# First and last key block in one block of scores, and query evictions moved to ScalarE, in an adaLN transformer layer on eight cores

## What was changed

In quads with five blocks the scores of the last block are copied over those of the first, under the mask (`copy_predicated`, 128 columns within PSUM), and minimum, exponential, scaling, transposes and evictions run over four blocks (512 columns). The two mask matmuls of these steps go. Once in a quad, when its transposes are evicted, VectorE splits the joined block with two multiplications by 0/1 masks of 128x512 each, into the first and the fifth block of `s_pt`, and the product with the values takes five blocks as before; it comes one step later. The evictions of the query tiles go from VectorE to ScalarE, behind the exponential of the step. Left out of the diff below are the declarations: a type, the input `tmask`, its tile `s_tm` and two semaphores.

```diff
--- before.py
+++ after.py
@@ -116,6 +117,16 @@
 
 def key_blocks(qc):
     return min(qc + 1, 5)
+
+
+def score_blocks(qc):
+
+
+    return min(qc + 1, 4)
+
+
+
+JOINED = [sum(key_blocks(i % 16) == 5 for i in range(k)) for k in range(65)]
 
 
 def build():
...
@@ -406,6 +422,7 @@
     def gpsimd_program(e):
         e.dma_start(id_bf[:, :], ident).then_inc(d_k, 16)
         e.dma_start(s_mask[:, :, :], mask).then_inc(d_m, 16)
+        e.dma_start(s_tm[:, :, :], tmask).then_inc(d_m, 16)
 
         def load_ca(s):
             e.dma_start(wa[s][:, :, :], slab(wmod, CA * D + s * 512)
...
@@ -667,7 +684,7 @@
                     e.wait_ge(dt_fr[q % 2], q // 2 + 1)
                 if m == 0:
                     e.wait_ge(kb_d, 1)
-                    e.wait_ge(d_m, 16)
+                    e.wait_ge(d_m, 32)
                     e.wait_ge(ln_ea, 32)
                     e.wait_ge(ln_ed, 32)
                 elif m % 64 == 0:
...
@@ -681,22 +698,21 @@
                 n = min(nb, 4)
                 e.matmul(PSf[:, o:o + 128 * n], ql,
                          k_fm[g][:, c0 * 128:(c0 + n) * 128],
-                         start=True, stop=False, skip_group_check=True)
+                         start=True, stop=(nb == 5), skip_group_check=True)
                 if nb == 5:
-                    e.matmul(PSf[:, o + 512:o + 640], ql,
-                             k_fm[g][:, qc * 128:(qc + 1) * 128],
-                             start=True, stop=False, skip_group_check=True)
-                    e.matmul(PSf[:, o:o + 128], id_bf[:, :], s_mask[:, 0, :],
-                             start=False, stop=True, skip_group_check=True)
-                o += 128 * (nb - 1)
-                e.matmul(PSf[:, o:o + 128], id_bf[:, :], s_mask[:, 1, :],
-                         start=False, stop=True, skip_group_check=True
-                         ).then_inc(at_qk, 1)
+                    mm = e.matmul(PSf[:, o + 512:o + 640], ql,
+                                  k_fm[g][:, qc * 128:(qc + 1) * 128],
+                                  start=True, stop=True, skip_group_check=True)
+                else:
+                    o += 128 * (nb - 1)
+                    mm = e.matmul(PSf[:, o:o + 128], id_bf[:, :], s_mask[:, 1, :],
+                                  start=False, stop=True, skip_group_check=True)
+                mm.then_inc(at_qk, 1)
             if todo:
                 dense(*todo[0])
             if 2 <= m < 258:
                 it = m - 2
-                nb = key_blocks(it // 4 % 16)
+                nb = score_blocks(it // 4 % 16)
                 e.wait_ge(at_nm, it + 1)
                 if it >= 1:
                     e.wait_ge(at_te, it)
...
@@ -707,12 +723,15 @@
                 mm.then_inc(at_tr, 1)
             for part in todo[1:]:
                 dense(*part)
-            if m >= 6 and (m - 6) % 4 == 0 and m - 6 < 256:
-                k = (m - 6) // 4
+            if m >= 7 and (m - 7) % 4 == 0 and m - 7 < 256:
+                k = (m - 7) // 4
                 g, qc = k // 16, k % 16
                 nb = key_blocks(qc)
                 c0 = qc - nb + 1
-                e.wait_ge(at_te, 4 * (k + 1))
+                if nb == 5:
+                    e.wait_ge(at_sp, JOINED[k + 1])
+                else:
+                    e.wait_ge(at_te, 4 * (k + 1))
                 if k >= 1:
                     e.wait_ge(at_ae, k)
                 for b in range(nb):
...
@@ -1005,14 +1024,19 @@
             if m < 32:
                 shift(2 + m // 16, m % 16)
             if m < 256:
-                w = 128 * key_blocks(m // 4 % 16)
+                w = 128 * score_blocks(m // 4 % 16)
                 e.wait_ge(at_qk, m + 1)
+                if key_blocks(m // 4 % 16) == 5:
+                    o = m % 2 * 1024
+                    e.copy_predicated(PSf[:, o:o + 128], s_mask[:, 0, :].bitcast(U16),
+                                      PSf[:, o + 512:o + 640]).then_inc(at_jn, 1)
+                    e.wait_ge(at_jn, 4 * JOINED[m // 4] + m % 4 + 1)
                 e.tensor_reduce(negmax[:, m % 2:m % 2 + 1],
                                 PSf[:, m % 2 * 1024:m % 2 * 1024 + w], AX.X,
                                 ALU.min).then_inc(at_mx, 1)
             if 1 <= m < 257:
                 it = m - 1
-                w = 128 * key_blocks(it // 4 % 16)
+                w = 128 * score_blocks(it // 4 % 16)
                 e.wait_ge(at_ex, it + 1)
                 mark(e.reciprocal(rsum[:, it % 2:it % 2 + 1],
                                   esum[:, it % 2:it % 2 + 1]))
...
@@ -1020,8 +1044,19 @@
                 e.tensor_scalar(s_p[:, it % 3, 0:w], s_p[:, it % 3, 0:w],
                                 rsum[:, it % 2:it % 2 + 1], None,
                                 ALU.mult).then_inc(at_nm, 1)
-            if m >= 7 and (m - 7) % 4 == 0 and m - 7 < 256:
-                k = (m - 7) // 4
+            if m >= 6 and (m - 6) % 4 == 0 and m - 6 < 256:
+                k = (m - 6) // 4
+                if key_blocks(k % 16) == 5:
+                    e.wait_ge(at_te, 4 * (k + 1))
+                    p0 = s_pt[:, k % 2, 0, :, :]
+                    parts = [s_tm[:, i, :].unsqueeze(1).broadcast_to([128, 4, 128])
+                             for i in range(2)]
+                    mark(e.tensor_tensor(s_pt[:, k % 2, 4, :, :], p0, parts[0],
+                                         ALU.mult))
+                    settle()
+                    e.tensor_tensor(p0, p0, parts[1], ALU.mult).then_inc(at_sp, 1)
+            if m >= 8 and (m - 8) % 4 == 0 and m - 8 < 256:
+                k = (m - 8) // 4
                 g, qc = k // 16, k % 16
                 e.wait_ge(at_av, k + 1)
                 e.tensor_scalar(
...
@@ -1033,8 +1068,8 @@
                 if hi < 16:
                     continue
                 if tile[0] == "q":
-                    q_evict(*tile[1:])
-                elif tile[0] == "wo":
+                    continue
+                if tile[0] == "wo":
                     wo_evict(tile[1])
                 elif tile[1] == GA_:
                     ga_evict(IDX[tile], tile[2])
...
@@ -1166,7 +1201,7 @@
             if m >= 2:
                 it = m - 2
                 quad = it // 4
-                nb = key_blocks(quad % 16)
+                nb = score_blocks(quad % 16)
                 e.wait_ge(at_tr, it + 1)
                 if it % 4 == 0 and quad >= 2:
                     e.wait_ge(at_av, quad - 1)
...
@@ -1183,6 +1218,13 @@
                              AF.Exp, bias=negmax[:, m % 2:m % 2 + 1],
                              scale=-1.0,
                              accum_out=esum[:, m % 2:m % 2 + 1]).then_inc(at_ex, 1)
+            for tile, lo, hi in PLAN[m]:
+                if tile[0] == "q" and hi == 16:
+                    j, r = tile[1:]
+                    t = IDX[tile]
+                    e.wait_ge(dt_mm, t + 1)
+                    e.activation(q_fm[:, j % 2, r, :], bank(6 + t % 2), AF.Identity,
+                                 bias=0.0, scale=-QSCALE).then_inc(dt_fr[t % 2], 1)
         e.wait_ge(at_av, 64)
         for w in range(3, 64):
             if w % 4 == 3:
...
@@ -1222,13 +1264,14 @@
     mask = np.zeros((128, 2, 128), np.float32)
     mask[:, 0, :] = np.where(j > i, 0.0, BIG)
     mask[:, 1, :] = np.where(j <= i, 0.0, BIG)
-    return mask, np.eye(128, dtype=np.float32)
+    tmask = np.stack([i <= j, i > j], 1).astype(np.float32)
+    return mask, tmask, np.eye(128, dtype=np.float32)
 
 
 def kernel(**inputs):
     f32 = lambda a: np.ascontiguousarray(np.asarray(a, np.float32))
     x = f32(inputs["L0_attn_x"])
-    mask, ident = _host_consts()
+    mask, tmask, ident = _host_consts()
     cols = lambda a, n: f32(np.asarray(a, np.float32).reshape(n, 128).T)
     common = {
         "wq": f32(inputs["L0_attn_Wq"]),
```

More of the change, by code:

```diff
@@ L12 @@
 F8 = mybir.dt.float8e4
+U16 = mybir.dt.uint16
 AF = mybir.ActivationFunctionType
@@ L141, in build @@
     mask = dram("mask", [128, 2, 128], F32, "ExternalInput")
+    tmask = dram("tmask", [128, 2, 128], F32, "ExternalInput")
     yout = dram("y", [T, D], F32, "ExternalOutput")
@@ L212, in build @@
     sy = sb("sy", [128, 2, 512], BF16, O_Q + 19456)
+    s_tm = sb("s_tm", [128, 2, 128], BF16, O_Q + 22272)
     h2b = [sb("h2b0", [128, 16, 512], BF16, O_B),
@@ L292, in build @@
     at_av = sem("at_av")
+    at_jn = sem("at_jn")
+    at_sp = sem("at_sp")
     at_ae = sem("at_ae")
@@ L1246 @@
         "mask": mask,
+        "tmask": tmask,
     }
```

## What the kernel has to compute

```python
allowed = jnp.where(c < WIN, c > r, c - WIN <= r)          # WIN = 512
scores = jnp.where(allowed, q @ k.T * scale, NEG)          # 16 heads, 4 key heads, 128 wide
attn = softmax(scores)
x = x + ga * ((attn @ v) @ Wo)                             # h = layernorm(x) * (1 + ca) + sa
h = layernorm(x) * (1 + cb) + sb
x = x + gb * (down(silu(gate(h)) * up(h)))                 # fp8 weights, 2048 -> 6144 -> 2048
# sa, ca, ga, sb, cb, gb = silu(c) @ wmod
```

## Where the time went without the edit

| | before |
|---|---|
| time, median of 3 runs | 3106.7 us (3101.29 to 3555.85) |
| profiled execution | 3099.69 us, span 3098.2 us, granted clock 0.982 |
| busy over the span | PE 94%, DVE 30%, ACT 20%, POOL 5% |
| busy from 600 to 650 us (50 us, in attention) | PE 47.91, DVE 40.06, ACT 38.39 us, granted clock 1.00 |
| chain that ended last | PE 88%, DMA 4%, DVE 3%, ACT 1% |

### One profiled run, no edit

How to read it: one execution, slowest core, us unless ns; L and a number is a source line. 1 busy time by engine, 2 the same in 40 slices (tenths; PEclk the granted TensorE clock), 3 DMA queues, 4 the chain that set the end, 5 groups by cost and what they waited for, 6 DMA issues and landing times.

```text
span 3098.2 us, 39298 instructions; the slowest of 8 cores (3082.9 to 3098.2 us)
## 1 busy us (share of the span) xinstructions
PE 2914.1 (94%) x15064; PEld 1382.9 (45%) x15064; DVE 931.9 (30%) x1873; ACT 609.2 (20%) x1158; POOL 159.5 (5%) x144
## 2 busy tenths in 40 slices
PE   1597999998899999999999998999999999999999
PEld 0253555554444444444444443444444444444444
DVE  3444878777766401111111010111111111101111
ACT  0121667675522320010000000000010001100000
POOL 1012000000000000000000000000000000000000
PEclk9799999999999999999999999999999999999999
DMA  9986444438435953664878468636536355825663
GB/s 200 157 133 78 60 56 68 70 43 125 107 136 148 173 74 28 49 61 34 73 85 62 78 80 93 90 72 64 42 29 54 28 41 42 61 21 68 91 87 75
DMA packets 259013, 242.81 MB, mean 78 GB/s; under 512 B 6032, under 2 KB 235536, under 8 KB 252432
## 3 DMA queue, kind: packets, MB, share of 16 engines
q0 software_dynamic: 227728, 146.91, 50.5%
q1 hardware_dynamic: 31104, 93.39, 9.5%
HBM read 500.42 MB, written 37.75 MB: 174 GB/s over the span
## 4 chain that ended last, share of the span: by engine, by line
PE 88%; DMA 4%; DVE 3%; issue 2%; another core or an unknown queue 2%; ACT 1%; DVEq 0%; SPq 0%; POOL 0%; ACTq 0%; POOLq 0%
PE PSf L753 21%; PE PSf L745 21%; PE PSf L790 21%; PE PSf L625 6%; PE PSf L616 6%; PE PSf L719 2%; PE PSf L704 2%; PE PSf L682 2%; DMA wa<-wmod 1%; PE PSf L591 1%; DMA d<-dw 1%; PE PSf L600 1%; PE PSf L570 1%; DMA h2s<-h2st 1%
## 5 line engine op out<-in xcount | busy, mean ns | idle before, releaser
L753 PE MATMUL PSf<-h2b,gu 128*128 128x512 bf16 x3072 | 694.4, 379 | 0.0
L745 PE MATMUL PSf<-h2b,gu 128*128 128x512 bf16 x3072 | 694.4, 379 | 0.0
L790 PE MATMUL PSf<-d,fuse 128*128 128x512 fp8e4 x3072 | 665.9, 380 | 16.1 <-DMA d<-dw 13.8
L1056 DVE SCALAR_TENSOR_TENSOR fuse<-PSf,gsus,sy 128x512 bf16<-128x512 f32 x192 | 144.2, 751 | 1169.0 <-PE PSf L753 1167.2
L790 PEld LDWEIGHTS PSf<-d,fuse 128*128 128x128 bf16 x3072 | 301.0, 98 | 381.1 <-issue 20.7
L753 PEld LDWEIGHTS PSf<-h2b,gu 128*128 128x128 fp8e4 x3072 | 300.6, 98 | 362.5
L745 PEld LDWEIGHTS PSf<-h2b,gu 128*128 128x128 fp8e4 x3072 | 300.3, 98 | 360.6
L1203 ACT ACTIVATE sy<-PSf,gsus 128x512 bf16<-128x512 f32 x192 | 132.0, 688 | 1514.8 <-PE PSf L745 1514.8
L625 PE MATMUL PSf<-wos,at 128*128 128x512 bf16 x1024 | 230.9, 383 | 0.0
L1079 DVE TENSOR_TENSOR yt<-PSf,gb_b 128x512 f32<-128x512 f32 x64 | 44.3, 692 | 578.0 <-PE PSf L790 557.5
L1010 DVE TENSOR_REDUCE negmax<-PSf 128x1 f32<-128x640 f32 (+4 forms) x256 | 188.5, 736 | 60.8 <-PE PSf L692 58.7
(11 more groups left out here) (90 smaller groups left out, 1608.7 us busy)
## 6 DMA issues: line engine op xcount, KB each, us to landing
wb<-wmod POOLq DMA_DIRECT2D x12, 2048.0 KB, 19.1
gu<-gw POOLq DMA_DIRECT2D x24, 1024.0 KB, 18.1
gu<-uw POOLq DMA_DIRECT2D x24, 1024.0 KB, 28.3
d<-dw POOLq DMA_DIRECT2D x48, 512.0 KB, 9.7
xs<-x SPq DMA_DIRECT2D x16, 1024.0 KB, 13.7
x1c<-x SPq DMA_DIRECT2D x16, 1024.0 KB, 6.8
x1s<-x1c SPq DMA_DIRECT2D x16, 1024.0 KB, 4.8
yx<-x1s SPq DMA_DIRECT2D x64, 256.0 KB, 4.0
```

The source lines that it names most:

```text
L745: mm = e.matmul(bank(g % 2 * 2), gu8[:, p % 2, 0, kc, mi * 128:(mi + 1) * 128], h2b[tt][:, kc, :], start=(kc == 0), stop=(kc == 15))
L753: mm = e.matmul(bank(g % 2 * 2 + 1), gu8[:, p % 2, 1, kc, mi * 128:(mi + 1) * 128], h2b[tt][:, kc, :], start=(kc == 0), stop=(kc == 15))
L790: mm = e.matmul(bank(tc), fuse[:, m, tc * 128:(tc + 1) * 128], d8[g % 8][:, mi, :], start=(m == 0), stop=(m == NM - 1))
L1056: e.scalar_tensor_tensor(fuse[:, m, tt * 512:(tt + 1) * 512], bank(g % 2 * 2 + 1), gsus[:, 48 + m:49 + m], sy[:, g % 2, :], ALU.mult, ALU. ...
```

## Measured

The edit hardly moved the run time (+0.36%).

The changed kernel takes 3113.04 us (median of 9 runs) against 3104.91 us (also of 9) for the kernel before. In some executions the cores of one die showed a lower granted clock (0.91 in one, 0.98 otherwise), and without those the ratio is 1.0036, 95% interval 1.0024 to 1.0048. That is 11 us slower, clear of the noise, where 14 us faster had been forecast. The profiled execution took 3113.04 us. Its page first: busy time and share of two engines over the span, and the chain of waits.

What follows compares the result with a forecast made beforehand. TensorE sets attention's pace before; afterwards VectorE would bound each quad at 7.5 to 7.6 us instead of 7.81, and 0.2 to 0.3 us over 48 quads saves 10 to 15 us: 3093 us, between 3068 and 3130.

Steps and rivals of the forecast that it cites:

- Durations on VectorE: Attention quad of five blocks: copy 0.29 us plus 0.1 wait, each 128x512 multiplication 0.42 us, 0.1 wait between them.
- The rival that was named: Attention: multiplications at full price per column, VectorE 8.05 us a quad, some 8.3 with stalls, 3131 us; no separate chance given.
- VectorE would bound the quad: Plain attention quad after the change: VectorE needs 7.5 us, more than TensorE's 7.16, so VectorE sets the period.
- At 7.5 to 7.6 us: Predicted period of an attention quad of five blocks after the change, against 7.81 us before.
- The forecast's sum, 7.5: VectorE's time per quad: 6.26 - 0.68 - 0.55 + 1.56 + 0.94 = 7.5 us.
- the period would be VectorE's own time: Attention quad takes VectorE's near 7.5 to 7.6 us; stalls of scores and transposes were added only in the rival.
- 31 us is the most the matmuls can give back: Attention: TensorE falls from 7.81 to 7.16 us a quad, 31 us over 48 quads, the matmuls' upper limit.
- TensorE sets the pace before: Attention before the change: TensorE bounds it, busy 47.91 of 50 us from 600 to 650 us, VectorE 40.06.
- Forty-eight times a plain quad: Attention gain reckoned as 0.2 to 0.3 us a quad over 48 quads, 10 to 15 us.
- The range: Whole kernel's predicted time: between 3068 and 3130 us, around 3093.
- within 2%: Whole kernel: time within 2% of the kernel before, chance 0.91.
- some 17 (0.34 us over 48 quads): Attention: what VectorE's 7.5 us a quad, against TensorE's 7.16, takes back from the matmuls' 31 us.

## Afterwards

### Why the prediction was wrong

**The cause.** The change without its copy and its multiplications is worth 48 us of attention: with both left out, the time from the first to the last score matmul fell from 535.9 to 487.5 us and the kernel to 0.984 of the time before. What remains there is the narrower block and the query evictions on ScalarE; the evictions moved alone, in the kernel before, gave nothing (0.9998). The multiplications then take back 9 us (496.6), and the copy under the mask with the wait for its result 45 us more (541.9), so that attention ends 6 us longer than before. (In the other order the copy takes 29 us, to 516.6, and the multiplications 25: the two make each other worse.) The copy is the main cause: added alone to the kernel before it cost 43.5 us of attention and made the kernel take 1.0117 times as long. The other part of the loss, about 8 us, lies ahead of attention, and its cause is open (below). The forecast had the copy and the multiplications in its sum, as time of VectorE; the steps below tell where it went wrong all the same.

**Durations on VectorE: right.** The forecast priced the copy like a minimum over 128 columns (0.29 us; 0.291 measured) with a wait of 0.1 behind it (0.11), and each multiplication at half the price per column (0.42 us; 0.42 measured). Of the multiplications the Trainium skill, page "VectorE: DVE Perf Modes", section "The perf-mode tier table (the rule you actually need)", says that a tensor_tensor of bf16 operands in SBUF runs at twice the plain rate and no faster; the trace agrees, with 0.42 us where the price per column of the minimum would have made near 0.68. The rival that was named, multiplications at full price, was not what happened.

**That VectorE would bound the quad: right. At 7.5 to 7.6 us: nearly.** With the multiplications made but nobody waiting for them, a plain quad (five blocks, no modulation tile) took 7.64 us, and VectorE had no gap above 0.11 us in it. The forecast's sum, 7.5, had such a wait behind each copy and between the multiplications, but not the 0.11 us from the reciprocal to the scaling in each step; against these stand the 0.08 us by which independent instructions overlap.

**That the period would be VectorE's own time: wrong, and in attention this step turned the sign.** The quad took 8.08 us. The missing 0.44 us is a wait that goes round: TensorE works in a fixed order, so the product with the values cannot start before the end of the second multiplication (0.48 us idle at that place), the next scores stand behind that product, and VectorE waits for those (0.34 us). Letting nobody wait for the multiplications, with all of them still made, brought attention from 541.9 to 532.8 us, 3 us below the kernel before, and the kernel from 1.0036 to 1.0013; it stayed above 1 with attention still starting 7 us later than before (296.0 us against 289.3). The forecast had the stall only in its rival, and there tied to slower multiplications. In the two profiled executions the forecast missed by 28 us (14 us lower forecast, 14 higher measured): 9 are this wait, 8 the later start of attention, and the other 11 are the sum's 0.1 us a quad (5 us) and the reckoning by 48 plain quads (below).

**That 31 us is the most the matmuls can give back, because TensorE sets the pace before: wrong.** Leaving out the copy and the multiplications gave 48 us. Before the change a plain quad took 7.81 us, in steps of 1.88, 1.80, 2.60 and 1.53, of which the trace shows these starts:

```profile
614.86 0.38 PE L682 MATMUL PSf<-k_fm,q_fm 128*128 128x512 bf16 x1
...
616.74 0.38 PE L682 MATMUL PSf<-k_fm,q_fm 128*128 128x512 bf16 x1 [0.19 <-ACT s_p L1181]
...
618.54 0.38 PE L682 MATMUL PSf<-k_fm,q_fm 128*128 128x512 bf16 x1
```

By the shortest step and five matmuls 0.215 us apart, TensorE alone would have needed four times 1.52 and 1.07 for the product, 7.15. The remaining 0.66 us were already waits for VectorE and ScalarE, which the narrower block shortens too, since minimum, exponential and scaling run over a fifth less. The busy share hid it: TensorE showed 47.91 of 50 us, 96%, where by this estimate its work filled 92%. The Trainium skill, page "Trainium Kernel Development and Optimization", section "Performance Expectations", calls matmul busy time a bad metric for how close a kernel is to roofline, because matmuls are pipelined; the trace agrees, by these two numbers. Whether the query eviction on VectorE had a part in these waits stays open: moved to ScalarE alone it changed nothing (0.9998), but there it lengthened TensorE's waits for the exponential (from 0.19 to 0.36 us a quad). Once the joined block had filled VectorE, the same move was worth half a per cent (1.0085 without it, 1.0036 with it).

**Forty-eight times a plain quad: too simple.** A plain quad lost 0.27 us, which would make 13 us; attention lost 6. Of the groups of 16 steps with quads of five blocks throughout, up to step 191, the four without a modulation tile lost 1.2 us each (31.3 and 32.6 us before and after in one) and the five with one 0.5 (34.3 and 34.4 in one). That TensorE has more there to fill its waits with is the likely reason; it was not tried.

**What the forecast did not have at all: the head, what runs ahead of attention.** The first score matmul starts 8 us later, and in every kernel with the joined block it started at 293.5 to 297.5 us, in every one without it at 285.8 to 289.9. It starts with the first modulation weights, whose matmuls begin at 52.5 us in place of 48.6. Their four loads are issued within 0.6 us of the same time in all kernels, and the last of them lands at 114.8 to 118.3 us with the joined block and at 103.7 to 108.9 without, so the time goes between issue and landing. The new load of the masks alone does not explain it: added to the kernel before it made 1.0007 (289.9 us), and moved away in the changed one it left 1.0042, with the first score matmul 4 us earlier. Nor do the copy instruction (286.6 us with it, 295.6 without), the multiplications (295.8 without them) or the query evictions (296.2 with them back). No other instruction differs ahead of attention. Why these programs' weights land later stays open.

The range held the time, and so did "within 2%"; the direction did not. That the time stayed so near is in part luck: 48 us gained and 54 us lost nearly cancel, where the forecast had 31 and some 17 (0.34 us over 48 quads).

### What to carry to other kernels

Where two engines hand each other small steps in fixed order with two buffers between them, price an addition by where it stands in the loop and not by an engine's spare busy time: 0.40 us of copy and wait ahead of each minimum came through to the end as 0.24 us a step (45 us over 192 steps; 0.15 where the multiplications were left out), on an engine that had shown 20% idle. Ask of every new wait which engine then stands still, and what is queued behind it. And try a trade's two halves apart: here the change without its new work on VectorE was worth 48 us, and that work cost 54.

### What the runs showed of the hardware

- Independent VectorE instructions start about 0.08 us before the recorded end of the one before (a scaling from 615.64, 0.35 long; the next start 615.91); one that waits for its predecessor's result starts 0.11 us after it (615.91 plus 0.29; 616.31). Such a dependence therefore costs about 0.19 us, two thirds of the copy's own duration.
- A copy under a 16-bit mask of 128 columns within PSUM took 0.291 us, like a minimum over 128 columns (0.288). A query eviction of 128x512 took 0.593 us on ScalarE and 0.682 on VectorE.
- A head whose instructions were the same, but for one load that alone did not explain it, brought the first score matmul at 293.5 to 297.5 us in seven programs and at 285.8 to 289.9 in the four others, by one profiled execution of each.
